# Mamba stage: input projection and convolution moved ahead, dt's steps moved to ScalarE and GpSimd; local transformer: mask products in two row groups, layer loop written out

### Which function is being tuned?

```python
# Mamba (d_inner 256, d_state 16, 4 taps)
xz = x @ W_in + b_in
x_proj, z = jnp.split(xz, 2, axis=-1)
x_conv = conv1d(x_proj, conv_k, causal, depthwise) + conv_b
xa = silu(x_conv)
dt_int, B_c, C_c = jnp.split(xa @ W_xp + b_xp, [DT_RANK, DT_RANK + D_STATE], axis=-1)
dt = jax.nn.softplus(dt_int @ W_dt + b_dt)
A = -jnp.exp(A_log)
def step(h, inp):
    x_t, dt_t, B_t, C_t = inp
    h = jnp.exp(dt_t[..., None] * A) * h + dt_t[..., None] * B_t[:, None, :] * x_t[..., None]
    return h, jnp.sum(C_t[:, None, :] * h, axis=-1)
y = (scan(step) + xa * D_ssm) * silu(z) @ W_out + b_out

# local transformer, 6 layers
sim = jnp.einsum('bhwie,bhwje->bhwij', bq, bk2) * QK_SCALE   # 32 queries x 64 keys per window
sim = jnp.where(mask, -jnp.finfo(sim.dtype).max, sim)        # key before i or after i + 32, or padding
out = jnp.einsum('bhwij,bhwje->bhwie', jax.nn.softmax(sim, -1), bv2)
x = attn_layer(shift_tokens(x), ...) + x
x = ffn_layer(shift_tokens(x), ...) + x
```

### What was edited?

In the Mamba stage a new list, `early`, runs two items ahead in groups 6 and 7: the input projection of x and its bias move there from group 0 of the next item's front part, and the first tile's convolution to group 7; the second tile's goes from group 2 to group 0. dt's ReLU moves from VectorE to ScalarE, dt's sum from VectorE to GpSimd. In the local transformer each of the two mask products takes 64 rows of a mask copied twice per half and a 64-row placement matrix instead of a 128-row identity. The layer loop is written out in Python, so the code holds six copies of a layer; the inner loops over items stay.

```diff
+    halves = [start[WIN:2 * WIN], start[0:WIN]] * 2, [mask[WIN:2 * WIN], mask[0:WIN]] * 2
+    out["L1_mask"] = np.stack([np.concatenate(h, 0) for h in halves], 1)
...
-            with engine_loop(eng, 0, L - 1) as l:
-                layer(l, False)
-            layer(L - 1, True)
+            for l in range(L):
+                layer(l, l == L - 1)
...
+            pool.memset(place[:, :], 0.0).then_inc(sg["zeros"], 1)
...
+            for r in range(0, P, WIN):
+                first, last = (0, 1) if r % 64 else (1, 4)
+                pool.tensor_copy(place[r:r + WIN, WIN * first:WIN * last].rearrange("p (w i) -> p w i", i=WIN),
+                                 ident_at(r).to_broadcast([WIN, last - first, WIN])).then_inc(sg["zeros"], 1)
...
                 for k in range(2):
-                    pe.matmul(to[:, 512 * k:512 * k + 512], identb[:, :], mask[:, t, :, :].rearrange("p h c -> p (h c)"),
-                              start=True, stop=False, skip_group_check=True)
+                    r = 64 * k
+                    pe.matmul(to[:, 512 * k:512 * k + 512], place[r:r + 64, :], mask[r:r + 64, t, :, :].rearrange("p h c -> p (h c)"),
+                              start=True, stop=False, skip_group_check=True, tile_position=(r, 0))
...
-        SOON = 4
+        SOON, EARLY = 4, 6
...
                     if more:
                         phase(n + 1, 1 - j, g)
+                    if early_too and g >= EARLY:
+                        early(n + 2, j, g)
...
                 if g == 6:
+                    pool.wait_ge(sg["relu"], n + 1)
+                    pool.wait_ge(sg["soft_log"], n + 1)
+                    pool.tensor_tensor(dt[:, j, :, :], dt[:, j, :, :], soft[:, :, :], ALU.add).then_inc(sg["dt"], 1)
                     pool.wait_ge(sg["dt"], n + 1)
...
+            def early(n, j, g):
+                if g == 6:
+                    hb = ln.h[:, bass.ds(n, 1), :].rearrange("p b s -> p (b s)")
                     wait(pe, sg["relu"], n)
                     wait(pe, sg["soft_abs"], n)
                     for t in range(CT):
                         last = pe.matmul(ps_a[:, t, :], w_in[:, t, :], hb, start=True, stop=True)
                     last.then_inc(sg["x_proj"], 1)
-                if g in (1, 2):
-                    t = g - 1
-                    pe.wait_ge(sg["x"], n + 1)
-                    for k in range(TAPS):
-                        last = pe.matmul(ps_a[:, t, :], taps[:, k, t, :], xpad[:, t, k:k + S], start=(k == 0), stop=(k == TAPS - 1))
-                    last.then_inc(sg["conv"], 1)
+                if g == 7:
+                    convolve(n, 0)
+
+            def phase(n, j, g):
+                hb = ln.h[:, bass.ds(n, 1), :].rearrange("p b s -> p (b s)")
+                if g == 0:
+                    convolve(n, 1)
...
-            def phase(n, j, g):
-                if g == 0:
+            def early(n, j, g):
+                if g == 6:
                     act.wait_ge(sg["x_proj"], n + 1)
                     for t in range(CT):
                         last = nc.scalar.activation(xpad[:, t, TAPS - 1:], ps_a[:, t, :], ACT.Identity, bias=b_in[:, t:t + 1])
...
+                if g == 5:
+                    wait(act, sg["decay"], G * (n - 1))
+                    wait(act, sg["u"], n - 1)
+                    for t in range(CT):
+                        last = nc.scalar.activation(dt[:, j, t, :], ps_a[:, t, :], ACT.Relu, bias=cols[:, 1, t:t + 1])
+                    last.then_inc(sg["relu"], 1)
...
-            def phase(n, j, g):
-                if g == 5:
-                    dve.wait_ge(sg["soft_abs"], n + 1)
-                    wait(dve, sg["decay"], G * (n - 1))
-                    wait(dve, sg["u"], n - 1)
-                    for t in range(CT):
-                        last = nc.vector.tensor_scalar(dt[:, j, t, :], ps_a[:, t, :], cols[:, 1, t:t + 1], 0.0, ALU.add, ALU.max)
-                    last.then_inc(sg["relu"], 1)
-                    dve.wait_ge(sg["relu"], n + 1)
-                    dve.wait_ge(sg["soft_log"], n + 1)
-                    nc.vector.tensor_tensor(dt[:, j, :, :].rearrange(flat), dt[:, j, :, :].rearrange(flat), soft[:, :, :].rearrange(flat),
-                                            ALU.add).then_inc(sg["dt"], 1)
```

More of the change, by code:

```diff
@@ L532, in shape_constants @@
     start = np.where(seen & ~((np.arange(P)[:, None] < WIN) & (c < WIN)), 0.0, -1e30).astype(f32)
-    out["L1_mask"] = np.stack([start, mask], 1)
+    halves = [start[WIN:2 * WIN], start[0:WIN]] * 2, [mask[WIN:2 * WIN], mask[0:WIN]] * 2
+    out["L1_mask"] = np.stack([np.concatenate(h, 0) for h in halves], 1)
     qs, ks = T["L1_ffn_q_scale"], T["L1_ffn_k_scale"]
@@ L2030, in stage_local_transformer @@
         mask = sb("mask", [P, 2, H // 2, 2 * WIN], BF16)
-        identb = sb("identb", [P, P], BF16)
+        place = sb("place", [P, P], BF16)
         xs = sb("xs", [P, 2, WIN + S])
@@ L2136, in body @@
                 if layer_ends:
-                    if isinstance(front.l, int):
+                    if front.l == L - 1:
                         other_halves(front)
@@ L2164, in next_layer @@
                     sp.sem_inc(sg["xw_moved"], 32 * AHEAD)
-                    sp.wait_ge(sg["zeros"], 8)
+                    sp.wait_ge(sg["zeros"], 12)
                     sp.wait_ge(sg["h"], B // 2)
@@ L2191, in _, with ident_at @@
             pool.memset(kT[:, :, :], 0.0).then_inc(sg["zeros"], 1)
+            pool.memset(place[:, :], 0.0).then_inc(sg["zeros"], 1)
             pool.wait_ge(sg["c_in"], 32)
-            pool.tensor_copy(identb[:, :], core.ident[:, :]).then_inc(sg["zeros"], 1)
+            pool.wait_ge(sg["zeros"], 6)
+            def ident_at(r):
+                return core.ident[r:r + WIN, r:r + WIN].rearrange("p (w i) -> p w i", w=1)
+            for r in range(0, P, WIN):
+                first, last = (0, 1) if r % 64 else (1, 4)
+                pool.tensor_copy(place[r:r + WIN, WIN * first:WIN * last].rearrange("p (w i) -> p w i", i=WIN),
+                                 ident_at(r).to_broadcast([WIN, last - first, WIN])).then_inc(sg["zeros"], 1)
+            pool.wait_ge(sg["zeros"], 10)
             for t in range(2):
@@ L2236, in _ @@
             pe.wait_ge(sg["ln_normed"], B // 2)
-            pe.wait_ge(sg["zeros"], 8)
+            pe.wait_ge(sg["zeros"], 12)
             def project(m, u):
@@ L2424, in _ @@
             ln.act(act)
-            act.wait_ge(sg["zeros"], 8)
+            act.wait_ge(sg["zeros"], 12)
             def square(m, u):
@@ L2735, in stage_mamba, with run, item @@
         staged = bs[0:ROWS, 0, 0, 0:N * P // S, :].rearrange("p n s -> p (n s)")
-        SOON = 4
+        SOON, EARLY = 4, 6
         flat = "p a b -> p (a b)"
         block = ctx.enter_context(nc.Block())
-        def run(eng, ahead, here, phase, back):
-            def item(n, j, more=True):
+        def run(eng, ahead, here, phase, back, early):
+            def item(n, j, more=True, early_too=True):
                 first = isinstance(n, int) and n == 0
@@ L2754, in item @@
                         phase(n + 1, 1 - j, g)
+                    if early_too and g >= EARLY:
+                        early(n + 2, j, g)
+            for g in range(EARLY, G):
+                early(0, 0, g)
             for g in range(G - 1):
                 phase(0, 0, g)
+            for g in range(EARLY, G):
+                early(1, 1, g)
             ahead(0, 0, 0)
             pairs(eng, B - 2, item)
-            item(B - 2, 0)
-            item(B - 1, 1, more=False)
+            item(B - 2, 0, early_too=False)
+            item(B - 1, 1, more=False, early_too=False)
             for g in range(4):
@@ L2805, in phase @@
                                      rows[j:j + 1, S * low:S * high].to_broadcast([P, S * (high - low)])).then_inc(sg[name], 16)
-            run(sp, idle, idle, phase, idle)
+            run(sp, idle, idle, phase, idle, idle)
         @block.gpsimd
@@ L2858, in idle @@
                 pass
-            run(pool, ahead, idle, phase, idle)
+            run(pool, ahead, idle, phase, idle, idle)
         @block.tensor
@@ L2896, in here, with convolve @@
                     summed(n - 1, 1 - j, G - 1)
-            def phase(n, j, g):
-                hb = ln.h[:, bass.ds(n, 1), :].rearrange("p b s -> p (b s)")
-                if g == 0:
+            def convolve(n, t):
+                pe.wait_ge(sg["x"], n + 1)
+                for k in range(TAPS):
+                    last = pe.matmul(ps_a[:, t, :], taps[:, k, t, :], xpad[:, t, k:k + S], start=(k == 0), stop=(k == TAPS - 1))
+                last.then_inc(sg["conv"], 1)
+            def early(n, j, g):
+                if g == 6:
+                    hb = ln.h[:, bass.ds(n, 1), :].rearrange("p b s -> p (b s)")
                     wait(pe, sg["relu"], n)
@@ L2942, in idle @@
                 pass
-            run(pe, idle, here, phase, back)
+            run(pe, idle, here, phase, back, early)
         @block.scalar
```

(4 more changed lines are left out.)

### What did one profiled run look like?

The page is one execution under the profiler, slowest core; times in us unless marked ns, Lnnn a source line. Parts: engine busy times, 40 slices in busy tenths (PEclk is TensorE's granted clock), DMA queues, the critical chain, the costliest instruction groups (busy, mean ns, idle before and its releaser), DMA issues. The chain is left out here.

```text
span 5593.5 us, 131603 instructions
## 1 busy us (share of the span) xinstructions
PE 4965.8 (89%) x50569; PEld 3367.7 (60%) x50569; DVE 3940.6 (70%) x6558; ACT 3356.1 (60%) x5891; POOL 2640.4 (47%) x1661
## 2 busy tenths in 40 slices
PE   6888654898799999999999999999999999899897
PEld 3444232555477766776677677766776777566544
DVE  5888798676577777776777677767776777567553
ACT  4666422455566666666666666666666666555444
POOL 3666311000456555665566556655565556366200
PEclk8999856999899999999999999999999999899898
DMA  2111000000100010001000100010001000000020
GB/s 72 71 61 60 20 0 0 7 2 2 31 11 11 11 33 11 11 11 33 11 11 11 33 12 11 11 32 13 11 11 31 12 11 11 14 2 2 24 61 19
DMA packets 76228, 113.84 MB, mean 20 GB/s; under 512 B 22496, under 2 KB 53424, under 8 KB 72048
## 3 DMA queue, kind: packets, MB, share of 16 engines
q1 hardware_dynamic: 67744, 110.60, 7.2%
q10 hardware_dynamic: 8256, 0.03, 0.1%
HBM read 70.38 MB, written 2.49 MB: 13 GB/s over the span
## 5 line engine op out<-in xcount | busy, mean ns | idle before, releaser
L2201 POOL TENSOR_TENSOR lt_qk<-lt_qk,lt_rot 128x1024 f32<-128x1024 f32 x384 | 907.0, 2362 | 225.8 <-DVE lt_rot L2564 225.8
L2211 POOL TENSOR_TENSOR lt_prob<-lt_prob,lt_total 128x1024 f32<-128x1024 f32 x192 | 365.1, 1902 | 1086.9 <-DVE lt_total L2586 1086.9
L2248 PE MATMUL lt_ps<-lt_w_qk,lt_xs 128*128 128x512 f32 x1536 | 744.2, 608 | 43.6 <-issue 30.5
L2206 POOL TENSOR_TENSOR lt_qk<-lt_qk,lt_rnorm 128x1024 f32<-128x1024 f32 x384 | 726.4, 1902 | 109.7 <-ACT lt_rnorm L2440 102.2
L2299 PE MATMUL lt_ps<-lt_z,lt_fold 128*128 128x256 f32 x3072 | 678.9, 379 | 1.2 <-ACT lt_z L2468 1.2
L2299 PEld LDWEIGHTS lt_ps<-lt_z,lt_fold 128*128 128x128 f32 x3072 | 583.6, 190 | 121.6 <-ACT lt_z L2468 24.8
L2561 DVE TENSOR_TENSOR lt_qk<-lt_ps,lt_table 128x1024 f32<-128x1024 f32 x384 | 468.8, 1221 | 93.2 <-ACT lt_sq L2430 85.0
L2564 DVE TENSOR_TENSOR lt_rot<-lt_ps,lt_table 128x512 f32<-128x512 f32 x768 | 491.3, 682 | 0.0
L2576 DVE TENSOR_REDUCE lt_nmax<-lt_ps 128x16 f32<-128x1024 f32 x192 | 229.4, 1195 | 367.7 <-PE lt_ps L2267 367.7
L2571 DVE TENSOR_REDUCE lt_norm<-lt_sq 128x16 f32<-128x1024 f32 x384 | 464.7, 1210 | 0.0
L2248 PEld LDWEIGHTS lt_ps<-lt_w_qk,lt_xs 128*128 128x128 f32 x1536 | 271.7, 192 | 272.8 <-issue 268.2
(11 more groups left out here) (405 smaller groups left out, 9994.7 us busy)
## 6 DMA issues: line engine op xcount, KB each, us to landing
mb_bs<-mb_rows SPq DMA_DIRECT2D x16, 1536.0 KB, 7.9
lt_xw<-lt_xw SPq DMA_DIRECT2D x192, 128.0 KB
mb_bs<-mb_rows SPq DMA_DIRECT2D x16, 512.0 KB, 4.4
mo_gate_b<-mo_rows SPq DMA_DIRECT2D x16, 512.0 KB, 5.7
lt_xs<-h SPq DMA_DIRECT2D x96, 64.0 KB, 1.9
lt_w_qk<-in_L_ffn_Wqkv SPq DMA_DIRECT2D x6, 1024.0 KB, 5.2
lt_xs<-h SPq DMA_DIRECT2D x96, 63.8 KB, 1.9
lt_wvT<-in_L_wvT SPq DMA_DIRECT2D x6, 512.0 KB, 7.1
```

Source lines behind the costliest of these rows:

```text
L2201: pool.tensor_tensor(qk[:, u, :, :], qk[:, u, :, :], rot[:, u % 2, :, :], ALU.add).then_inc(sg["added"], 1)
L2206: pool.tensor_tensor(qk[:, u, :, :], qk[:, u, :, :], rnorm[:, u, :, :].to_broadcast([P, H, DH]), ALU.mult).then_inc(sg["qk"], 1)
L2248: last = pe.matmul(AT[u][:, 512 * k:512 * k + 512], xs[:, m.j, c:c + P], w_qk[:, a, 512 * k:512 * k + 512], start=True, stop=True)
```

### What were the times without the change?

| what | us |
|---|---|
| median of 3 runs (5594.19 to 5598.34) | 5596.23 |
| the profiled execution's own time | 5595.3 |
| its span | 5593.5 |
| TensorE busy | 4965.8 (89%) |
| VectorE busy | 3940.6 (70%) |
| ScalarE busy | 3356.1 (60%) |
| GpSimd busy | 2640.4 (47%) |
| 200 to 400 us (Mamba): TensorE, VectorE, ScalarE, GpSimd busy | 165.78, 180.00, 123.96, 130.62 |
| TensorE idle before the product of line 2248, put down to "issue" | 30.5, in 10 places, longest 5.8 |

### What did the forecast say?

The prediction took Mamba, about 34 us per item over 16 items, to be set by VectorE. Mamba 29, mask products 7 and written-out layers 4 us summed to 40 us less, 5556 us; range 5520 to 5582 us.

### Did it help?

The kernel now needs 1.4% less time.

| what | before | after |
|---|---|---|
| median, us | 5595.21 (4 runs) | 5518.77 (5515.94 to 5521.02, 4 runs) |
| ratio | | 0.9862 (95% interval 0.9845 to 0.9879) |
| the profiled span, us | 5593.5 | 5519.3 |
| Mamba: first scan's start to the last one's | 538.7 | 472.7 |
| local transformer: first mask product to the last | 3347.8 | 3331.2 |

The kernel is 76 us faster, about twice the 40 us forecast, and just outside the range. Of the 74.2 us by which the spans differ, 66.0 lie between Mamba's scans and 16.6 in the local transformer; the stretches around them are 8.4 us longer together.

A forecast was written before the change was run, and what follows sets the result against it.

The forecast's parts named there:

- dt's steps off VectorE: Mamba: dt's two steps, 0.87 and 1.27 us between two scans, leave VectorE, saving 2.14 us per item over 16 items.
- Projection and convolution ahead: Mamba: TensorE load shifts from groups 1 and 2 to 6, 7 and 0; output projection about 1 us later, losing 0.3 us per item.
- the strongest way to a slower time: Mamba: fuller TensorE delays spread, read, output projection 3 us an item; written-out code adds 6 us; 5616 us, slower: 0.04.
- Mask products in two row groups: Local transformer: the mask pair takes about 0.38 us instead of 0.59; about 0.07 us per item remains, 7 us over 96 items.
- Layers written out: Local transformer's layer loop: writing it out touches only issue gaps, 30.5 us in 10 places; 4 us less counted.

### Why was the prediction half the size?

The direction was right, and so were two of the four terms; one was wrong in sign and one too low. The term with the wrong sign, 0.3 x 16 = 5 us of loss forecast, brought 33 us between the scans, which is as much as the whole miss of 36 us; layers written out added 12 us more than forecast, and stages that the change left alone took some of it back. (What a part alone saved is worked out from its ratio to the kernel before, as timed in the same session, where that took 5598.73 to 5600.25 us.)

- **dt's steps off VectorE, forecast 2.14 us per batch item: right.** The group of states that held them on VectorE fell from 5.55 to 3.46 us. With this part alone the time from the first scan to the last fell by 32.9 us, 2.06 per item, and the kernel by 23 us.
- **Projection and convolution ahead, forecast as a loss of 0.3 us per item: wrong. This is the step that failed.** It gains about 2.1 us per item: on top of dt's move the scans fell by another 33.1 us. The prediction named the gain (the silus of group 2 no longer wait for the convolution), but gave it no number, though the rows of the kernel before had it: 1.99 us in which ScalarE waited for TensorE ahead of the silus, and behind them 2.01 us in which VectorE waited for the decay. Against this gain it set an output projection that would come 1 us later. It came at the same place, 8.02 us after the scan of group 0, before and after: from group 5 to group 7 TensorE had stood still for up to 1.75, 1.34 and 3.44 us in an item, waiting for `read`, so what moved there filled idle time; and the four products behind the 3.44 us, which had run at half speed (3.58 us), now took 1.88. That ScalarE "already waits 2.30 us" for the projection counted for nothing, as a later start of the wait doesn't move its end.
- **Which part of the move matters.** Not the place of the last convolution: with the second tile's convolution back in group 2 and all else changed, the kernel took 5530.12 us, a ratio of 0.9877 against 0.9862, some 8 us more, not 32; the scans took 7.4 us more. TensorE's list in groups 1 and 2 was about 2 us too long for the silus, and taking one convolution of 1.89 us off it cures most of that: 0.26 us of ScalarE's 1.99 are left. Nor was it the clock: with dt's steps moved alone the granted clock over 200 to 400 us was 0.97, and VectorE's wait of 2.01 us stayed in every item.
- **The two moves help each other, which the sum had no term for.** Alone they measured 0.9958 and 0.9961, together 0.9892, not 0.9919; in the scans 32.9 and 19.1 us alone, 66.7 together. With the convolution ahead and dt still on VectorE, TensorE idled 2.59 us behind dt's steps and in ten of 15 items its products ran slower right after (2.56 to 3.57 for 1.88 us). Now that time was on the chain, as the convolution and the output projection stood behind it: VectorE waited 1.55 us more in each of the ten items behind slow products, and in none of the other five. That is the delay which the prediction had named as the strongest way to a slower time, at half its size. With dt gone that idle time is 0.48 us or less in all but the last items, and the granted clock over 200 to 400 us is 0.98, against 0.97 with dt's steps moved alone, 0.93 with the convolution ahead alone and 0.90 before; of the two levels of 1.2 and 2.4 GHz it is nearly all at the higher one. The Trainium skill's page "TensorE: Matmul & The Clock Gate", section "Part 1: The HAM clock gate", says that TensorE runs at 1.2 GHz when idle and at 2.4 GHz once busy. By that rule the slow products should stand behind its idle time; the trace agrees, with 3.02 us behind a gap of 2.59, though not every such gap was followed by slow ones (1.88 us behind one of 2.40).
- **Mask products in two row groups, forecast 7 us: right, with its reason.** The pair takes 0.39 us instead of 0.59; alone it brought 8 us (ratio 0.9986), not the 40 that all pairs would be worth, as the second pair meets ScalarE's copy of kT and waits 0.25 us for it, 0.14 before. The 0.38 us forecast for a pair came without its working: scaled by the prediction's own costs, 0.125 against 0.236 us, 0.59 would give 0.31. The Trainium skill, "TensorEngine Tiling (Array Packing)", Key Properties, says that different tiles can load weights and multiply in parallel; the trace agrees, with the pair's starts 0.01 us apart at most, 0.21 before.
- **Layers written out, forecast 4 us: too low.** Alone it took 16 us off (ratio 0.9972). The forecast took a small part of the 30.5 us of issue gaps. In fact four of them, 5.28 to 5.81 us each, stood at the outer loop's four jumps, and they shrank to 1.29 to 1.37 us, 16.8 us less together, which is as much as the kernel gained. The half-speed products behind them went at three of the four ends; what that is worth was not told apart.
- **Left open.** The local part's two gains don't add: from the first mask product to the last, mask alone took 3339.1 us, layers alone 3329.9, the whole change 3331.2. The same code there, in the four kernels that left it as before, took from 3347.8 to 3354.2 us, so a difference of about 6 us in this stage can't be put down to a cause. In the changed kernel's trace three of those four layer ends have slow products again (3.6 us for 1.96), two of them behind gaps of only 1.28 and 1.29 us, one behind a gap of 3.02 us, now for VectorE's b_up. That longer gap is hardly chance: it stands at the same layer end, with 2.98 us, in the kernel with the second tile's convolution back in group 2, and not with layers written out alone; what makes it is open. Dt's move alone gave 23 us in the medians for 32.9 in the scans: in its profile the local transformer took 6.4 us more than before and the rest 5.9 us more, all of it unchanged code. Part of that lies in the comparison, as the profiled execution of the kernel before (5595.3 us) was 3 to 5 us faster than its medians later; the rest is open.

The main cause of the 76 us is Mamba: its part alone took 60 us off the kernel (5538.08 us, ratio 0.9892) and 66.7 us off the time from its first scan to its last, half by taking dt's 2.09 us per item out of VectorE's chain, half by taking away the 2.0 us per item in which VectorE waited for a decay that stood behind silus that stood behind TensorE's backlog.

### What carries over to other kernels?

Follow a stall of the bottleneck engine back through each engine to the one that had no wait of its own, and price the removal by that wait (here 1.99 us on ScalarE for 2.01 us on VectorE) before pricing what the moved work may delay. Here work moved into TensorE's idle time cost nothing, as the products behind it ended no later, so count the idle time of each group along with the load. And where two moves feed one chain, time them together as well: here one shortened TensorE's idle time, and kept its products fast, for the other. Last, look at a loop's jumps one by one: four of them were worth 16 us here.

### What did the runs show of the hardware?

- The residual step on VectorE (line 298, 256 elements, two operands in SBUF) took 0.48 us before and 1.55 after. GpSimd's drive ran beside it, and in both kernels the step ended 0.28 us behind the end of the drive (483.55 and 483.27 after; 508.22 and 507.94 before), and 0.27 to 0.29 us behind it in every other item of the two with a drive beside the step. With none beside it, at the end of the stage, it took 0.48 us (562.18 after). The drives:

```profile
480.91 2.36 POOL L2846 TENSOR_TENSOR mb_drive<-mb_u,mb_bs 128x1024 f32<-128x1024 f32 x1 [1.10 <-DVE mb_state L3057]
```

```profile
505.58 2.36 POOL L2829 TENSOR_TENSOR mb_drive<-mb_u,mb_bs 128x1024 f32<-128x1024 f32 x1 [1.58 <-DVE mb_state L3022]
```

So it didn't run slowly, it waited until GpSimd was through, and the profile shows that as busy time. The Trainium skill, "SBUF — State Buffer", section "SBUF: two separate sides", states this rule: a VectorE operation with two SBUF inputs and a GpSimd operation that reads SBUF exclude each other for the whole instruction. The trace agrees. `read`, with one operand in PSUM, took its 1.22 us beside the same drives. The 1.07 us cost nothing here, as the decay that the next scan needs ended only at 483.49, and that scan began 0.08 us later, as it did before. But they are the reason why VectorE shows no gap in that group any more: a full busy share hid a wait, for GpSimd and for the decay.
- After 5.28 us without work TensorE's next products took 1.9 times as long (3.75 for 1.96, then 1.91 for 1.04), 2.7 us more, at a granted clock of 0.50. A gap that long isn't needed: in the changed kernel the same four products took 3.61 us behind 1.28 us of idle time, at 0.58 (1974 to 1978 us). That the kernel paid these microseconds isn't shown.
